# Attention block: heads turned by DMA, normalised through a PSUM bank, and worked in twos

## The diff under test

The 16 slots become 8, one per pair of heads. Tanh, exp and the low part of the probabilities run once per pair over 1024 columns, and the output of a pair has one PSUM bank in place of two. VectorE writes the normalised q and k of a pair to a PSUM bank of its own (`ps_n`); ScalarE copies it to float16, VectorE subtracts for the low part, both token-major, and SyncE issues two DMA transposes per pair (128 x 512 float16 each) that put them into `heads_T`. The float32 transposes on TensorE go away. The Newton steps run on VectorE with operands in the unused part of the output bank, nine operations in place of twelve, with the seed taken from -0.5 times the squared length. LayerNorm's application and the row selection run on GpSimd with the same operations as before. The value products wait for VectorE's normalise of the slot before.

```diff
-RSQRT_SEED = float(0x5F3759DF)
+RSQRT_SEED = float(0x5F3759DF - (1 << 22) - (1 << 30))
...
+SCALAR_STEPS = [
+    [("tanh",), ("q", 3, 1), ("exp",), ("half",), ("k", 2, 1), ("k", 3, 1)],
+    [("tanh",), ("oT", 0, -1), ("exp",), ("xT", 0, 2), ("oT", 1, -1), ("half",)],
+    [("tanh",), ("half",), ("exp",), ("oT", 2, -1), ("oT", 3, -1)],
+    [("tanh",), ("half",), ("exp",), ("hid", 0, 0), ("hid", 1, 0)],
+    [("tanh",), ("half",), ("exp",), ("q", 0, 2), ("q", 1, 2)],
+    [("tanh",), ("half",), ("exp",), ("v", 0, 1), ("v", 1, 1)],
+    [("tanh",), ("half",), ("exp",), ("k", 0, 2), ("k", 1, 2), ("v", 2, 1), ("v", 3, 1)],
+    [("tanh",), ("half",), ("exp",), ("q", 2, 2)],
+]
...
+    [("q", 2, 1), ("divide",), ("q", 3, 1), ("result",), ("sum", 3, 1), ("halves",), ("normalise",)],
+    [("sum", 4, 1), ("sum", 5, 1), ("divide",), ("xT", 0, 2), ("low", 0, 0), ("halves",), ("normalise",)],
+    [("sum", 6, 1), ("sum", 7, 1), ("halves",), ("divide",), ("seed", 0), ("low", 1, 0), ("seed", 1), ("normalise",)],
+    [("halves",), ("divide",), ("newton", 0), ("newton", 1), ("newton", 2), ("newton", 3), ("newton", 4),
+     ("newton", 5), ("normalise",)],
+    [("halves",), ("divide",), ("newton", 6), ("newton", 7), ("newton", 8), ("normalise",), ("norm_stats",), ("q", 0, 2)],
+    [("q", 1, 2), ("halves",), ("divide",), ("normalise",), ("sum", 0, 2), ("sum", 1, 2), ("v", 0, 1)],
+    [("v", 1, 1), ("halves",), ("divide",), ("normalise",), ("v", 2, 1)],
+    [("v", 3, 1), ("halves",), ("divide",), ("normalise",), ("sum", 2, 2)],
 ]
...
+    [("square", 2, 1), ("square", 3, 1), ("lo",)],
+    [("bias",), ("lo",)],
+    [("select",), ("lo",)],
     [("lo",)],
-    [("lo",)],
-    [("lo",)],
-    [("lo",)],
-    [("lo",)],
-    [("lo",)],
+    [("rstd",), ("lo",)],
+    [("norm_apply",), ("lo",)],
+    [("square", 0, 2), ("square", 1, 2), ("lo",)],
 ]
...
+NORMALISE_LEAD = 4
+SELECT_SLOT = 0
+STORE_SLOT = 2
+Y_PRODUCTS = {1: 4, 2: 4, 3: 3, 4: 4, 5: 4, 6: 1, 7: 4}
...
-        ps_o = ctx.enter_context(nc.psum_tensor("ps_o", [P, 2, 512], F32))
+        ps_o = ctx.enter_context(nc.psum_tensor("ps_o", [P, 512], F32))
         ps_aux = ctx.enter_context(nc.psum_tensor("ps_aux", [P, AUX_BANKS, 512], F32))
+        ps_n = ctx.enter_context(nc.psum_tensor("ps_n", [P, 512], F32))
...
+        newton_r = sb("newton_r", [P, TT * 2 * HEADS])
+        at = 4 * (DH + 1)
+        rnorm, minus_half_norm2, newton_a = [ps_o[:, at + i * TT * 2 * HEADS:at + (i + 1) * TT * 2 * HEADS] for i in range(3)]
+        halves16 = sb("halves16", [P, 4, 2, TT * 2, P], F16)
+        heads_T = sb("heads_T", [P, 2, PAIRS, TT, 2, P], F16)
         v_hi = sb("v_hi", [P, 2, TT, HEADS, DH + 1], BF16)
         v_lo = sb("v_lo", [P, 2, TT, HEADS, DH], BF16)
-        clamped = sb("clamped", [P, RING, TT * seq])
-        probs = sb("probs", [P, RING, TT * seq])
-        probs_lo = sb("probs_lo", [P, RING, TT * seq], F16)
+        clamped = sb("clamped", [P, 2, TT * seq])
+        probs = sb("probs", [P, RING, 2, TT * seq])
+        probs_lo = sb("probs_lo", [P, RING, 2, TT * seq], F16)
...
+            def turn_heads(st, ahead, pair):
+                b, _, _ = st.batch(ahead)
+                wait(sp, scores_done, 2 * PAIRS * (b - 1) + 2 * pair + 2)
+                for half, made in enumerate((half_hi_made, half_lo_made)):
+                    sp.wait_ge(made, PAIRS * b + pair + 1)
+                    sp.dma_start(heads_T[:, half, pair].rearrange("p t j n -> p (t j) n"),
+                                 halves16[:, pair % 4, half].rearrange("p a n -> p (a n)"),
+                                 transpose=True).then_inc(heads_turned[pair % 4], 16)
...
-                elif kind == "qkT":
-                    if k % 2 == 0:
-                        wait(pe, qk_normed, 4 * b + k // 2 + 1)
-                    for j in range(2):
-                        for t in range(TT):
-                            at = j * HEADS * DH + k * P
-                            ins = pe.transpose(bank[:, (j * TT + t) * P:(j * TT + t + 1) * P],
-                                               qk[:, par, t, at:at + P], ident[:])
...
             def scores(st, pair):
                 b, par, _ = st.batch(0)
-                wait(pe, qkT_split, PAIRS * b + pair + 1)
-                wait(pe, clamp_done, HEADS * b + 2 * pair)
+                wait(pe, heads_turned[pair % 4], 32 * ((PAIRS * b + pair) // 4 + 1))
+                wait(pe, clamp_done, PAIRS * b + pair)
                 hi, lo, q, k = 0, 1, 0, 1
                 for t in range(TT):
-                    keys = slice(t * P, (t + 1) * P)
                     for i, (left, right) in enumerate(((hi, hi), (lo, hi), (hi, lo))):
                         for odd in range(2):
                             rows = slice(DH * odd, DH * odd + DH)
                             ins = pe.matmul(ps_scores[:, odd, t * seq:(t + 1) * seq],
-                                            heads_T[rows, pair, left, k, keys], heads_T[rows, pair, right, q],
+                                            heads_T[rows, left, pair, t, k], heads_T[rows, right, pair, :, q],
                                             start=(i == 0), stop=(i == 2))
                             if t == TT - 1 and i == 2:
                                 ins.then_inc(scores_done, 1)
-            def values(st, ahead, h):
+            def values(st, s, ahead, pair):
                 b, par, _ = st.batch(ahead)
-                pair = h // 2
-                if h == 0:
+                if pair == 0:
                     wait(pe, v_split, 4 * b + 4)
-                wait(pe, lo_made, HEADS * b + h + 1)
-                if h % 2 == 0:
-                    wait(pe, o_normed, PAIRS * b + pair - 1)
-                buf = h % RING
-                hi = probs[:, buf].bitcast(BF16)[:, 1::2]
-                for t in range(TT):
-                    at = (t * 2 + h % 2) * (DH + 1)
-                    full = ps_o[:, pair % 2, at:at + DH + 1]
-                    for u in range(TT):
-                        col = slice(u * seq + t * P, u * seq + (t + 1) * P)
-                        pe.matmul(full, hi[:, col], v_hi[:, par, u, h], start=(u == 0), stop=False)
-                        pe.matmul(full[:, 0:DH], hi[:, col], v_lo[:, par, u, h], start=False, stop=False)
-                        ins = pe.matmul(full, probs_lo[:, buf, col], v_hi[:, par, u, h],
-                                        start=False, stop=(u == TT - 1))
+                wait(pe, lo_made, PAIRS * b + pair + 1)
+                wait(pe, o_normed, PAIRS * b + pair)
+                n = st.batch(0)[0]
+                wait(pe, qk_normed, min(PAIRS * n + s - 1 + NORMALISE_LEAD + 1, PAIRS * batches))
+                if s == 3:
+                    wait(pe, seed_made, min(2 * (n + 2), 2 * batches))
+                if s in (4, 5):
+                    wait(pe, newton_step, min(9 * (n + 2) - (3 if s == 4 else 0), 9 * batches))
+                buf = pair % RING
+                for j in range(2):
+                    h = 2 * pair + j
+                    hi = probs[:, buf, j].bitcast(BF16)[:, 1::2]
+                    for t in range(TT):
+                        at = (t * 2 + j) * (DH + 1)
+                        full = ps_o[:, at:at + DH + 1]
+                        for u in range(TT):
+                            col = slice(u * seq + t * P, u * seq + (t + 1) * P)
+                            pe.matmul(full, hi[:, col], v_hi[:, par, u, h], start=(u == 0), stop=False)
+                            pe.matmul(full[:, 0:DH], hi[:, col], v_lo[:, par, u, h], start=False, stop=False)
+                            ins = pe.matmul(full, probs_lo[:, buf, j, col], v_hi[:, par, u, h],
+                                            start=False, stop=(u == TT - 1))
                 ins.then_inc(attended, 1)
...
+            def tanh(st, pair):
+                b, _, _ = st.batch(0)
+                wait(act, scores_done, 2 * PAIRS * b + 2 * pair + 2)
+                wait(act, probs_done, PAIRS * b + pair)
+                nc.scalar.activation(clamped[:].rearrange("p j n -> p (j n)"),
+                                     ps_scores[:].rearrange("p j n -> p (j n)"), ACT.Tanh).then_inc(clamp_done, 1)
+            def exp(st, pair):
+                b, _, _ = st.batch(0)
+                wait(act, clamp_done, PAIRS * b + pair + 1)
+                wait(act, attended, PAIRS * b + pair + 1 - RING)
+                nc.scalar.activation(probs[:, pair % RING].rearrange("p j n -> p (j n)"),
+                                     clamped[:].rearrange("p j n -> p (j n)"), ACT.Exp, bias=LIFT,
+                                     scale=SOFTCLAMP * DH ** -0.5).then_inc(probs_done, 1)
+            def half(st, ahead, pair):
+                b, _, _ = st.batch(ahead)
+                act.wait_ge(qk_normed, PAIRS * b + pair + 1)
+                wait(act, heads_turned[pair % 4], 32 * ((PAIRS * b + pair) // 4))
```

(188 more changed lines are left out.)

298 lines of the change are left out of this document (77 added, 221 removed), and 13 rows, old and new, of the table AUX.

## The program it belongs to

```python
def reference(tokens, norm_w, Wq, Wkv, Wo, q_gamma, k_gamma, W1, b1, W2, b2, scale):
    x = tokens                                   # (32, 256, 128) float32
    xn = _layernorm(x)                           # eps 1e-5
    # attention: 16 heads of 64
    a = _rmsnorm(xn, norm_w)
    q = a @ Wq; k, v = split(a @ Wkv)            # 128 -> 1024 each
    q = _head_rmsnorm(q, q_gamma)                # q / max(|q|, 1e-12) * (gamma + 1) * 8
    k = _head_rmsnorm(k, k_gamma)
    sim = einsum('bhid,bhjd->bhij', q, k)
    sim = tanh(sim / 50.0) * 50.0 * 64 ** -0.5
    att = (softmax(sim) @ v) @ Wo
    # feed-forward: hidden 512, its weights changed by products of token rows 1 to 16
    even, odd = xn[:, 1:17][:, ::2], xn[:, 1:17][:, 1::2]
    m1 = (even[:, :4, :, None] * odd[:, :4, None, :]).reshape(B, 512, 128)
    m2 = (even[:, 4:, :, None] * odd[:, 4:, None, :]).reshape(B, 128, 512)
    h = gelu(xn @ (W1 + scale * m1).T + b1)
    return x + att + (h @ (W2 + scale * m2).T + b2)
```

## Where the time went without the edit

| what | value |
|---|---|
| median of three executions | 1263.25 us (1262.8 to 1263.63) |
| the profiled execution | 1261.8 us, span 1259.8 us |
| granted TensorE clock, mean | 0.992 |
| ScalarE: tanh, 512 columns, x512 | 310.3 us busy, 606 ns each, 124.5 us idle before, nearly all for the scores |
| VectorE: LayerNorm's application (two groups) | 46.1 + 20.0 us |
| VectorE: row selection (four groups) | 40.8 + 21.8 + 13.5 + 9.0 us |
| GpSimd: Newton (four groups) | 31.2 + 30.8 + 30.7 + 28.0 us |
| DMA engines, mean | 15 GB/s |

### Profiler output for the unedited kernel

The page is one execution under the profiler, slowest core; times in us unless marked ns, Lnnn a source line. Parts: engine busy times, 40 slices in busy tenths (PEclk is TensorE's granted clock), DMA queues, the critical chain, the costliest instruction groups (busy, mean ns, idle before and its releaser), DMA issues.

```text
span 1259.8 us, 36165 instructions
## 1 busy us (share of the span) xinstructions
PE 1165.6 (93%) x13897; PEld 972.3 (77%) x13897; DVE 1032.2 (82%) x2153; ACT 1082.2 (86%) x2055; POOL 917.6 (73%) x1105
## 2 busy tenths in 40 slices
PE   3789999999999999999999999999999999999988
PEld 2468887778877778878778878778878778878777
DVE  6788889888889888889888889888889888888862
ACT  3589898889898889888888988888988888988885
POOL 4477777777777777877777877777777777777663
PEclk9899999999999999999999999999999999999999
DMA  4000000000000000000000000000000000000000
GB/s 132 10 11 11 14 16 7 15 15 11 15 15 7 15 15 11 15 15 7 15 15 11 14 16 7 15 15 11 14 15 7 15 15 15 10 11 11 11 6 9
DMA packets 32224, 19.41 MB, mean 15 GB/s; under 512 B 3508, under 2 KB 31288, under 8 KB 32056
## 3 DMA queue, kind: packets, MB, share of 16 engines
q1 hardware_dynamic: 32056, 17.12, 4.7%
HBM read 12.13 MB, written 4.19 MB: 13 GB/s over the span
## 4 chain that ended last, share of the span: by engine, by line
PE 42%; DVE 25%; ACT 19%; issue 11%; POOL 1%; ACTq 0%; POOLq 0%
PE ps_scores L481 8%; ACT probs L563 6%; PE ps_aux L455 5%; DVE qk L729 4%; PE ps_aux L448 4%; PE ps_aux L406 4%; PE ps_y L525 4%; DVE heads_T L738 3%; DVE sel_rows L760 3%; DVE qk L694 3%; PE ps_aux L408 3%; PE ps_aux L407 3%; ACT L596 3%; DVE norm L667 3%; ACT hid L596 3%
## 5 line engine op out<-in xcount | busy, mean ns | idle before, releaser
L905 POOL TENSOR_TENSOR probs_lo<-probs 128x512 f16<-128x512 f32 x512 | 586.3, 1150 | 235.1 <-ACT probs L563 232.9
L555 ACT ACTIVATE clamped<-ps_scores 128x512 f32<-128x512 f32 x512 | 310.3, 606 | 124.5 <-PE ps_scores L481 124.4
L563 ACT ACTIVATE probs<-clamped 128x512 f32<-128x512 f32 x512 | 324.9, 635 | 0.4
L503 PE MATMUL ps_o<-v_hi,probs 128*128 128x65 bf16 x2048 | 240.0, 195 | 4.5 <-DVE o_sb L706 2.7
L504 PE MATMUL ps_o<-v_lo,probs 128*128 128x64 bf16 x2048 | 239.2, 193 | 0.0
L505 PE MATMUL ps_o<-v_hi,probs_lo 128*128 128x65 bf16 x2048 | 238.9, 194 | 0.0
L481 PE MATMUL ps_scores<-heads_T 64*128 64x256 f16 x3072 | 212.9, 271 | 14.2 <-ACT clamped L555 14.0
L406 PE MATMUL ps_aux<-w_hi,xhT_hi 128*128 128x512 f32 x384 | 191.5, 499 | 31.9 <-DVE qk L729 21.6
L503 PEld LDWEIGHTS ps_o<-v_hi,probs 128*128 128x128 bf16 x2048 | 192.1, 99 | 30.1 <-issue 18.2
L504 PEld LDWEIGHTS ps_o<-v_lo,probs 128*128 128x128 bf16 x2048 | 189.8, 99 | 5.0
L505 PEld LDWEIGHTS ps_o<-v_hi,probs_lo 128*128 128x128 f16 x2048 | 190.2, 98 | 0.0
(11 more groups left out here) (83 smaller groups left out, 2211.2 us busy)
## 6 DMA issues: line engine op xcount, KB each, us to landing
x_in<-in_L_attn_tokens_dram SPq DMA_DIRECT2D x32, 128.0 KB, 2.3
x_res<-in_L_attn_tokens_dram SPq DMA_DIRECT2D x32, 128.0 KB, 2.3
out_dram<-y_sb SPq DMA_DIRECT2D x32, 128.0 KB, 1.9
sel_raw<-xn SPq DMA_DIRECT2D x192, 4.0 KB
qk<-in_L_attn_Wkv_dram SPq DMA_DIRECT2D x2, 512.0 KB, 5.4
qk<-in_L_attn_Wq_dram SPq DMA_DIRECT2D x1, 512.0 KB, 3.6
qk<-in_L_ffn_W_dram SPq DMA_DIRECT2D x2, 256.0 KB
hid<-in_L_attn_q_gamma_dram SPq DMA_DIRECT2D x1, 512.0 KB, 7.0
```

Of the source, the lines that this page charges most:

```text
L503: pe.matmul(full, hi[:, col], v_hi[:, par, u, h], start=(u == 0), stop=False)
L555: nc.scalar.activation(clamped[:, buf], ps_scores[:, s % SCORE_BANKS], ACT.Tanh).then_inc(clamp_done, 1)
L563: nc.scalar.activation(probs[:, buf], clamped[:, buf], ACT.Exp, bias=LIFT, scale=SOFTCLAMP * DH ** -0.5).then_inc(probs_done, 1)
L905: g.tensor_tensor(probs_lo[:, buf], probs[:, buf], probs[:, buf].bitcast(BF16)[:, 1::2], ALU.subtract).then_inc(lo_made, 1)
```

## On the chip

Faster: a run takes 3.7% less time than it did.

The changed kernel takes 1215.66 us (median; 1213.6 to 1216.21) against 1263.03 us before, a ratio of 0.9626 with a 95% interval of 0.9608 to 0.9643: 47 us or 3.7% faster. The forecast was 1120 us with a range of 1050 to 1215. The direction was right; the time lies just above the range, and the gain is a third of the one forecast.

A forecast was written before the change was run, and what follows sets the result against it. No engine was taken as full alone; engines rotate, each needing 29 to 32 us per batch. With pair-step coupling, 33 to 34.5 us for 32 batches plus about 40 us start and end gave about 1120 us, range 1050 to 1215.

The forecast's parts named there:

- the sum for one batch: Per batch, every engine needs 29 to 32 us; with allowances for pair steps, 33 to 34.5 us for each of 32 batches.
- TensorE falls by 151.6 us: The 1024 float transposes of the heads, 151.6 us of TensorE, move to DMA, leaving TensorE at about 1014 us.
- joining two heads saves 90 us of ScalarE: Tanh and exp run once for two heads, 1.05 to 1.08 us per 1024 columns; ScalarE falls to about 990 us.
- 0.3 to 0.5 us for each pair step: Allowance for tighter coupling between engines (value products, shared PSUM bank, one output bank), for each of 256 pair steps.
- the feared way to be slower: 512 DMA transposes of 128 KB in one queue; at 2.5 us each they bind the kernel at about 1320 us; slower: 0.15.
- The rest of the sum: VectorE about 930 us; GpSimd about 945, with low part at 2.1 us and some 190 us of LayerNorm and selection added.

## Afterwards

### Why the forecast had the direction right and the size wrong

**The main cause of the gain is the transposes that left TensorE.** With 1024 float32 transposes put back on TensorE and everything else of the change kept, the kernel took 1268.8 us against 1215.7: the 53 us exceed the whole gain of 47. They stood right ahead of the scores in that run, so 53 us is their price at that place, and spread over the slots they might cost less. Two more parts carry the gain. With tanh and exp once per head again it took 1234.7 us (19 more). With the roots and the Newton operands in SBUF in place of PSUM, and TensorE's waits for them gone, it took 1305.7 us (90 more): VectorE's instructions then wait behind GpSimd's and its busy time rose by 197 us, and TensorE's granted clock averaged 0.958 against 0.992. These three add up to more than the gain. Either they overlap or other parts of the change cost time; no run tells these apart. The work that VectorE handed to GpSimd, which with the rest took 93 us off VectorE, was not given back by itself in any run, so its share of the gain stays open.

**The step that failed is the sum for one batch.** The forecast priced a batch at 33 to 34.5 us: 29 to 32 us for each engine and 0.3 to 0.5 us for each of eight pair steps. One period of the pipeline (one batch, eight slots, one per pair of heads) took 36.22 us. Three terms make up the gap of 2.5 us to the middle of the forecast, 33.75. First, the sum does not follow from its own terms: the fullest engine was put at 1014 us, 31.7 per batch, and with 2.4 to 4.0 us of pair steps that is 34.1 to 35.7, about 1.1 us more. Second, TensorE and ScalarE were both put too low; they took 1043.5 and 1041.7 us, 32.6 per batch, which is 0.9 more. Third, the pair steps then take 0.45 us each, nearer to the top of their allowance than to its middle, which is 0.4 more. Outside the period, start and end were put at 40 us and took 54.

**The step "TensorE falls by 151.6 us" was too large as work and larger still as time.** TensorE's busy time fell by 122 us, to 1043.5 and not 1014. The 151.6 us are the busy time of the transposes' group, part of which overlaps other work: put back, the same number of transposes showed a group of 154.2 us, but the engine's busy time rose by 106, and the time by 53.

**The step "joining two heads saves 90 us of ScalarE" was mis-sized.** It gave ScalarE 990 us of busy time; the measured busy time is 1041.7. The durations themselves were well estimated: 1.05 to 1.08 us for 1024 columns, measured 1.03 for tanh and 1.07 for exp (a straight line through the 383 ns for 256 columns and the 635 for 512 that it named would have given 1.14). What was wrong is that it subtracted durations. Consecutive instructions of ScalarE overlap: before, an exp started 0.49 us after a tanh of 0.60 us.

```profile
640.44 0.60 ACT L555 ACTIVATE clamped<-ps_scores 128x512 f32<-128x512 f32 x1
640.93 0.63 ACT L563 ACTIVATE probs<-clamped 128x512 f32<-128x512 f32 x1
```

The tanh and exp groups fell by 97.6 us, from 635.2 to 537.6, and ScalarE's busy time by only 40.5. An estimate from these two lines accounts for the rest: 512 instructions fewer are 512 overlaps of 0.11 us fewer, 56 us. Splitting them again added 37.6 us. How much of the 52 us missing from ScalarE reached the clock is less certain, as those 37.6 us moved the time by only 19.

**The step "0.3 to 0.5 us for each pair step" held as a number and was placed on the wrong base.** The slot takes 4.53 us (36.22 over 8); ScalarE is busy for 4.03 of it and TensorE for 4.02, a gap of 0.50. A part of that gap is that the full engine changes. A timeline of the kernel after, first ScalarE, where it is full, then what VectorE and TensorE wait for:

```profile
646.08 1.28 ACT L611 ACT_TABLE_LOAD   x1
647.37 1.57 ACT L611 ACTIVATE hid<-ps_aux,b_col 128x256 f32<-128x256 f32 x4
648.82 1.04 ACT L567 ACTIVATE clamped<-ps_scores 128x1024 f32<-128x1024 f32 x1
649.72 0.61 ACT L582 CAST halves<-ps_n 128x512 f16<-128x512 f32 x1
650.35 1.28 ACT L574 ACT_TABLE_LOAD   x1
651.65 1.06 ACT L574 ACTIVATE probs<-clamped 128x1024 f32<-128x1024 f32 x1
...
650.37 0.69 DVE L726 TENSOR_TENSOR halves<-ps_n,halves 128x512 f16<-128x512 f32 x1 [1.94 <-ACT halves L582]
...
653.26 0.19 PE L518 MATMUL ps_o<-v_hi,probs 128*128 128x65 bf16 x1 [0.57 <-DVE ps_n L718]
```

Two table loads and four Gelus fill ScalarE there, while VectorE waits 1.94 us for the copy at 649.72 and TensorE then waits for VectorE. From 656.4 to 665.4, TensorE has 8.96 us of work in 8.96 us, with the q, k and v products. This fits what the added work cost, only half of it reaching the clock: 53 of 106 us on TensorE, 19 of 37.6 on ScalarE. A run that moved work between slots bears it out. Nine output products per step, about 2.1 us of TensorE, went from the last three slots to the two slots ahead of them; five of the nine came from the two slots where TensorE is full, four from one where it is busy for 4.00 of 4.57 us. The kernel took 1199.8 us, 16 us or 0.5 us per step less, with no work removed. That is about a quarter of the work moved.

**The long waits in the profile were mostly not lost time.** TensorE's 131 us of waits for the normalise look like the price of the shared bank. Filling them with other TensorE work cut them to 82 us and made the kernel 17 us slower: exp and the division need the value products, and exp's wait for these grew from 27 to 50 us. Bringing ScalarE's copy ahead of tanh cut VectorE's wait for it from 165 to 90 us and made the kernel 19 us slower; ScalarE's own wait for the normalise grew from 12 to 107 us, and tanh stood behind it. What the shared bank's waits cost by themselves stays open: they were only taken away together with the PSUM placement. As the kernel stands, they keep TensorE out of the bank while VectorE uses it. The Trainium skill's page "PSUM — Partial Sum Buffer", section "PSUM bank collisions raise a hardware error", says that two engines must not touch one bank and quadrant at once, even at different columns. No run here shows that.

**The DMA turns, the feared way to be slower, cost nothing that shows.** The forecast had feared 1320 us if a turn holds its queue for 2.5 us. A turn of 128 x 512 float16 lands 2.5 us after its issue, against 2.4 for a plain 128 KB load, but its record on the queue lasts 1.26 us, and the scores' idle time names no DMA. The Trainium skill's page "Advanced Engine Details and Errata", section "X-Bar Transpose (TRN2)", says that transpose DMAs are as fast as regular ones. By the time to landing the trace agrees, with 2.5 against 2.4 us.

**The rest of the sum.** VectorE was forecast at about 930 us (939.6). GpSimd was forecast at about 945, though its terms add up to 937, and came out at 898.5. Two misses partly cancel there: a low part of 1024 columns took 1.90 us and not 2.1, which is about 50 us less in all, and the groups of the LayerNorm and selection work that it took over add up to 219 us and not 190.

### What to carry to other kernels

When several engines are each at 75 to 90%, cut one period of the pipeline into its slots and read which engine is full in each, before pricing a saving. Work taken out counts most in the slots where its engine is full (here work added to all slots alike cost half of its size), and moving work to slots where its engine waits can pay with nothing removed (here 16 us for about 2.1 us moved per step). Price a joined instruction by the distance between starts, not by durations, as neighbours overlap (0.49 against 0.60 us here). A wait that a profile shows is lost time only if something further on needs its end; try filling it before believing it. And a small VectorE operand may be worth a place in PSUM when GpSimd is busy beside it (689 against 1038 ns for the normalise).

### What the runs showed of the hardware that was not expected

- VectorE's operation on 64 columns with both inputs in SBUF took from 215 to 2760 ns, 1047 in the mean, with GpSimd busy for 73% of the span; with one input in PSUM and otherwise the same it took 219 to 228 ns in the kernel after.
- GpSimd paid less for it: the low part went from 1896 to 1970 ns when VectorE's operands came to SBUF.
- A 1024-column tanh takes 1032 ns where two of 512, 606 ns each, fill 1.09 us (280.1 us over 256): the second costs only 0.49 us more.
